# The keys of the second attention, split during the first attention instead of at the second one's start

## The diff under test

The raw keys get memory of their own at the end of the arena, so their load no longer waits for the first attention's end. ScalarE makes the high parts of batches 0 to 3 inside the first attention, and the selector copy after them; GpSimd makes the four low parts there, after that attention's norms and ahead of the adapters' norm. The second attention's norm is cut into pieces of 2, 2 and 4 batches: the first two run between the adapters' outputs of the first group. TensorE does the adapters' outputs of the second group only after the second attention's first stack and first two scores, and VectorE adds them, and takes the third piece's moments, between the second and the third maxima.

```diff
-L1F_WEIGHTS = 18400
+L1A_KEYS = 17952
+L1F_WEIGHTS = 16320
-    PIECES = {3: ((0, 1, 2, 3), (4, 5, 6), (7,))}
+    PIECES = {2: ((0, 1), (2, 3), (4, 5, 6, 7)), 3: ((0, 1, 2, 3), (4, 5, 6), (7,))}
...
 # l0_attention, gpsimd
             norm.gpsimd(pool, g)
+        pool.wait_ge(norm.rstd, NG)
+        for b in range(G):
+            m.early["keys_low"](pool, b)
 # l0_attention, scalar
                 gates(1, b - 2)
+                m.early["keys_high"](act, b - 2)
             if b + AHEAD < NB:
                 keys(b + AHEAD)
+        for b in range(2, G):
+            m.early["keys_high"](act, b)
+        m.early["selectors"](act)
 # adapters, vector
-        outputs(0)
-        next_moments(dve, 0)
-        next_head(dve)
-        outputs(1)
+        if first:
+            following = m.early["queries_norm"]
+            row = lambda b: m.xn_all[:, b, :]
+            outputs(0, (0, 1))
+            following.piece_moments(dve, 0)
+            outputs(0, (2, 3))
+            following.piece_moments(dve, 1)
+            following.piece_scale(dve, 0, row)
+            following.piece_scale(dve, 1, row)
+            m.early["late_update"] = lambda dve: outputs(1)
...
 # adapters, tensor
-        for g in range(NG):
-            outputs(g)
+        turns(0)
+        outputs(0)
+        turns(1)
+        if first:
+            m.early["late_outputs"] = lambda pe: outputs(1)
...
 # l1_attention, sync
-        sp.wait_ge(m.x_done, m.x_at(0, NB))
-        keys(0)
-        keys(1)
+        for b in range(KRING):
+            keys(b)
 # l1_attention, keys_low (GpSimd; was keys in gpsimd, with a wait for q_split)
+    def keys_low(pool, b):
+        pool.wait_ge(k_hi_ready, b + 1)
+        for a in range(2):
+            rows = slice(64 * a + 2 * HD, 64 * a + 3 * HD)
+            pool.tensor_tensor(k_stack[b % KRING][rows, :, :], k_raw[b % 2][rows, :, :], f(k_stack[b % KRING][rows, :, :]), ALU.subtract).then_inc(k_ready, 1)
+        pool.wait_ge(k_ready, 2 * b + 2)
 # l1_attention, gpsimd
-        queries(0)
-        keys(0)
-        queries(1)
-        keys(1)
+        pool.wait_ge(m.x_done, m.x_at(0, NB))
...
+        for b in range(RING):
             values(b)
-            if b + 2 < NB:
-                queries(b + 2)
-                keys(b + 2)
+        norm.piece_gpsimd(pool, 0)
+        norm.piece_gpsimd(pool, 1)
+        queries(0)
+        queries(1)
+        norm.piece_gpsimd(pool, 2)
+        for b in range(2, NB + 2):
...
+            if KRING <= b < NB:
+                pool.wait_ge(q_split, b + 1)
+                keys_low(pool, b)
 # l1_attention, vector
+            if b == 0:
+                m.early["late_update"](dve)
+                norm.piece_moments(dve, 2)
             if b < NB:
                 largest(b, 2)
...
                 largest(b, 3)
+            if b == 0:
+                norm.piece_scale(dve, 2, lambda n: m.xn_all[:, n, :])
 # l1_attention, tensor
                 score(b, i)
+            if t == 1:
+                m.early["late_outputs"](pe)
```

More of the change, by code:

```diff
@@ L654, in route, with outputs @@
                     dve.tensor_tensor(into, down, spread, ALU.mult).then_inc(hidden_ready, 1)
-        def outputs(g):
-            for j in range(G):
+        def outputs(g, places=range(G)):
+            for j in places:
                 b = G * g + j
@@ L673, in vector @@
         route(1)
-        outputs(0)
-        next_moments(dve, 0)
-        next_head(dve)
-        outputs(1)
+        if first:
[8 more added lines that the diff above has]
+            m.early["late_update"] = lambda dve: outputs(1)
+        else:
+            outputs(0)
+            next_moments(dve, 0)
+            next_head(dve)
+            outputs(1)
     def tensor(pe):
@@ L686, in project, with turns @@
                 mm.then_inc(projected, 1)
-        def outputs(g):
+        def turns(g):
             for j in range(G):
@@ L695, in outputs @@
                 mm.then_inc(turned, 1)
+        def outputs(g):
             pe.wait_ge(proj_ready, NB)
@@ L731, in l1_attention @@
     norm = Norm(m, stage)
+    m.used["f"] = L1A_KEYS
+    k_raw = [m.work([P, QUADS, D]) for _ in range(2)]
     m.used["f"] = L1A_ARENA
@@ L738, in l1_attention @@
     q_lo = m.xt_lo[:, :, :, :].rearrange("p c b n -> p (c b n)").rearrange("p (b d) -> p b d", b=NB)
-    k_raw = [m.work([P, QUADS, D]) for _ in range(2)]
     k_stack = [m.work([P, QUADS, D], F32R) for _ in range(KRING)]
@@ L771, in keys @@
             sp.dma_start(k_raw[b % 2][:, :, :], m.dram["l1a_k"][b, :, :].rearrange("p (q n) -> p q n", q=QUADS)).then_inc(k_in[b % 2], 16)
-        sp.wait_ge(m.x_done, m.x_at(0, NB))
-        keys(0)
-        keys(1)
+        for b in range(KRING):
+            keys(b)
         for b in range(NB):
-            if b + 2 < NB:
+            if KRING <= b + 2 < NB:
                 keys(b + 2)
@@ L784, in sync @@
                 sp.dma_start(f(q_stack[b % RING][row:row + 1, :, :]), f(lower[b % 2][4 * a:4 * a + 4, :])).then_inc(row_in, 16)
-    def gpsimd(pool):
[L787 to L796, removed]
+    def keys_low(pool, b):
[4 more added lines that the diff above has]
+        pool.wait_ge(k_ready, 2 * b + 2)
+    def gpsimd(pool):
         def queries(b):
@@ L817, in gpsimd @@
             pool.memset(ones_pad[:, e, HD * e:HD * e + HD], 1.0).then_inc(pads, 1)
-        for b in range(NB):
+        for b in range(RING):
             values(b)
-            if b + 2 < NB:
-                queries(b + 2)
-                keys(b + 2)
-    def head(dve):
-        dve.wait_ge(sel_ready, 1)
-        norm.scale(dve, 0, lambda j: m.xn_all[:, j, :])
+        norm.piece_gpsimd(pool, 0)
[4 more added lines that the diff above has]
+        for b in range(2, NB + 2):
+            if b >= RING + 2:
+                values(b - 2)
+            if b < NB:
+                queries(b)
+            if KRING <= b < NB:
+                pool.wait_ge(q_split, b + 1)
+                keys_low(pool, b)
     def vector(dve, next_moments, next_head):
[L829 to L832, removed]
         def largest(b, i):
@@ L873, in vector @@
                 largest(b, 3)
+            if b == 0:
+                norm.piece_scale(dve, 2, lambda n: m.xn_all[:, n, :])
+                dve.wait_ge(sel_in, 32)
+                m.step(dve.tensor_tensor(scale[:, :], m.tg[:, 1:2], gamma[:, :], ALU.mult))
         following = m.early["norm"]
@@ L880, in vector, with selectors, keys_high, scalar @@
         add(NB - 1)
-    def scalar(act):
+    def selectors(act):
         act.wait_ge(sel_in, 32)
         act.activation(sel[:, :, :, :], sel_raw[:, :, :, :], ACT.Copy).then_inc(sel_ready, 1)
[L886 to L889, removed]
+    def keys_high(act, b):
+        act.wait_ge(k_in[b % 2], 16 * (b // 2 + 1))
+        after(act, lowered, QUADS * (b - KRING + 1))
+        act.activation(k_stack[b % KRING][:, :, :], k_raw[b % 2][:, :, :], ACT.Copy).then_inc(k_hi_ready, 1)
+    def scalar(act):
         def queries(b):
@@ L917, in scalar @@
                 stack(b + 1)
-            if i == 3 and b + 2 < NB:
-                keys(b + 2)
+            if i == 3 and KRING <= b + 2 < NB:
+                keys_high(act, b + 2)
             if b == NB - 1 and i < 3:
@@ L1008, in tensor @@
                 products(*divmod(t - LAG - 2, 2))
-    return {"load": load, "moments": norm.moments, "head": head, "sync": sync, "gpsimd": gpsimd, "scalar": scalar, "vector": vector, "tensor": tensor}
+    m.early["selectors"], m.early["keys_high"], m.early["keys_low"], m.early["queries_norm"] = selectors, keys_high, keys_low, norm
+    return {"load": load, "moments": None, "head": None, "sync": sync, "gpsimd": gpsimd, "scalar": scalar, "vector": vector, "tensor": tensor}
 def in_blocks(bank, n):
@@ L1308, in tensor @@
                 second_products(c - LAG)
-    m.early = {"norm": norm, "weights": first_weights, "high_part": high_part, "low_rows": low_rows, "turn": turn}
+    m.early.update(norm=norm, weights=first_weights, high_part=high_part, low_rows=low_rows, turn=turn)
     return {"load": load, "moments": None, "head": None, "sync": sync, "gpsimd": gpsimd, "scalar": scalar, "vector": vector, "tensor": tensor}
```

## What the kernel has to compute

```python
x = x + jnp.tanh(g_xattn[0]) * _L0_xattn_ref(_layernorm(x), ctx_2048, ...)         # linear attention, 16 heads
x = x + jnp.tanh(g_ffn[0]) * _L0_ffn_ref(_layernorm(x), ...)                        # 8 adapters of rank 16, top 2
x = x + jnp.tanh(g_xattn[1]) * _L1_xattn_ref(_layernorm(x), ctx_2048, ctx_2048, L1_xattn_gamma)

def _L1_xattn_ref(q, k, v, gamma):             # q, k, v: (8, 128, 256); 8 heads of 16 rows
    qh, kh, vh = (t.reshape(B, 8, 16, 256) for t in (q, k, v))
    qk = jnp.einsum('bhdq,bhdl->bhql', qh, kh) * scale
    sm = jax.nn.softmax(qk, axis=-1)
    return gamma * jnp.einsum('bhql,bhdl->bhdq', sm, vh).reshape(B, 128, 256)
```

## The kernel as it stood

| what | value |
|---|---|
| time, median of 3 runs | 529.79 us |
| the profiled execution's own time / its span | 531.87 us / 529.8 us |
| TensorE busy | 401.8 us (76%) |
| VectorE busy | 347.9 us (66%) |
| ScalarE busy | 206.8 us (39%) |
| GpSimd busy | 160.5 us (30%) |
| chain that ended last, by engine | PE 62%, DVE 23%, POOL 4%, issue 4%, ACT 3%, DMA 3% |
| granted TensorE clock, mean | 0.854 of full |

### Its profile

The page is one execution under the profiler, slowest core; times in us unless marked ns, Lnnn a source line. Parts: engine busy times, 40 slices in busy tenths (PEclk is TensorE's granted clock), DMA queues, the critical chain, the costliest instruction groups (busy, mean ns, idle before and its releaser), DMA issues.

```text
span 529.8 us, 6819 instructions
## 1 busy us (share of the span) xinstructions
PE 401.8 (76%) x2572; PEld 308.9 (58%) x2572; DVE 347.9 (66%) x659; ACT 206.8 (39%) x315; POOL 160.5 (30%) x171
## 2 busy tenths in 40 slices
PE   4999685599998979899999999946589982001065
PEld 2566453355554568589989989945478872001064
DVE  2646777747889842345445445586776668999986
ACT  2441024247766542444454454224066524211012
POOL 1000204974763100222122122032323105866510
PEclk9999897559999979889999999978699995555559
DMA  8600200121221001011111210020210000000002
GB/s 264 195 2 1 80 1 0 41 80 42 51 93 35 29 1 37 24 40 44 58 40 46 56 40 1 1 91 2 58 31 1 1 1 0 0 0 1 1 0 79
DMA packets 12390, 20.73 MB, mean 39 GB/s; under 512 B 2010, under 2 KB 6214, under 8 KB 12358
## 3 DMA queue, kind: packets, MB, share of 16 engines
q1 hardware_dynamic: 12358, 20.30, 12.5%
HBM read 19.18 MB, written 1.05 MB: 38 GB/s over the span
## 4 chain that ended last, share of the span: by engine, by line
PE 62%; DVE 23%; POOL 4%; issue 4%; ACT 3%; DMA 3%; SPq 1%; DVEq 0%; ACTq 0%; POOLq 0%
PE banks L1021 12%; PE banks L1023 12%; PE banks L1022 12%; PE banks L989 3%; PE banks L429 3%; DVE xn_all L182 3%; PE banks L450 3%; PE banks L685 2%; DVE stats L171 2%; DVE arena_f L838 2%; PE banks L948 2%; DMA arena_r<-arena_r 2%; PE banks L969 1%; POOL rstd L195 1%; DVE arena_f L1697 1%
## 5 line engine op out<-in xcount | busy, mean ns | idle before, releaser
L1021 PE MATMUL banks<-arena_r 128*128 128x256 f32 x248 | 70.5, 284 | 1.0 <-DVE arena_f L1196 1.0
L1022 PE MATMUL banks<-arena_r 128*128 128x256 f32 x248 | 70.3, 283 | 0.0
L1023 PE MATMUL banks<-arena_r 128*128 128x256 f32 x248 | 70.3, 283 | 0.0
L1103 POOL TENSOR_TENSOR arena_r<-arena_f,arena_r 128x512 fp32r<-128x512 f32 x25 | 33.4, 1335 | 118.3 <-ACT arena_r L1119 118.3
L1185 DVE TENSOR_TENSOR arena_r<-arena_f,arena_r 128x1024 fp32r<-128x1024 f32 x25 | 35.0, 1400 | 51.4 <-ACT arena_r L1143 51.4
L1021 PE MATMUL banks<-xt_hi,arena_r 128*128 128x512 f32 x148 | 62.4, 422 | 8.2 <-DVE xt_lo L231 6.0
L1022 PE MATMUL banks<-xt_lo,arena_r 128*128 128x512 f32 x148 | 61.1, 413 | 0.0
L1023 PE MATMUL banks<-xt_hi,arena_r 128*128 128x512 f32 x148 | 61.1, 413 | 0.0
L838 DVE TENSOR_REDUCE arena_f<-banks 128x4 f32<-128x1024 f32 x32 | 38.6, 1215 | 18.2 <-PE banks L948 18.0
L1021 PEld LDWEIGHTS banks<-arena_r 128*128 128x128 f32 x248 | 47.7, 192 | 2.5 <-DVE arena_f L1196 1.1
L1022 PEld LDWEIGHTS banks<-arena_r 128*128 128x128 f32 x248 | 47.6, 192 | 1.2
(11 more groups left out here) (215 smaller groups left out, 862.2 us busy)
## 6 DMA issues: line engine op xcount, KB each, us to landing
arena_f<-in_l1f_w SPq DMA_DIRECT2D x25, 256.0 KB, 2.6
arena_f<-in_l1a_k SPq DMA_DIRECT2D x8, 512.0 KB, 3.6
arena_f<-in_l2f_w SPq DMA_DIRECT2D x6, 384.0 KB, 3.0
CT<-in_ctx_t SPq DMA_DIRECT2D x2, 512.0 KB, 5.7
X<-in_x SPq DMA_DIRECT2D x2, 512.0 KB, 7.7
CN<-in_ctx SPq DMA_DIRECT2D x1, 1024.0 KB, 11.0
out_x<-X SPq DMA_DIRECT2D x2, 512.0 KB, 3.0
arena_f<-in_l0a_w SPq DMA_DIRECT2D x1, 768.0 KB, 7.8
```

Source lines behind the costliest of these rows:

```text
L1021: pe.matmul(out, ll, rh, start=start, stop=False, skip_group_check=True)
L1022: pe.matmul(out, lh, rl, start=False, stop=False, skip_group_check=True)
L1023: return pe.matmul(out, lh, rh, start=False, stop=stop, skip_group_check=True)
L1103: pool.tensor_tensor(w_lo[c % PARTS][:, :], w[c % WRING][:, :], f(w_hi[c % PARTS][:, :]), ALU.subtract).then_inc(w_lo_ready, 1)
```

## On the chip

The kernel now needs 2.6% more time.

The changed kernel takes 543.63 us (median of 4 runs, 542.8 to 543.97) against 530.48 us of the kernel before: ratio 1.0255, 95% interval 1.0232 to 1.0279. It is slower. The profiled execution has a span of 542.1 us against 529.8 us. Every trace here is of one execution; in the later runs the executions of the kernel before took 529.04 to 535.86 us at mean granted clocks from 0.866 to 0.849, so what a window shows of the clock need not hold in every execution.

A forecast was written before the change was run, and what follows sets the result against it. At the second attention's start the prediction took the chain to run through VectorE and GpSimd, not TensorE. It summed +5.6 - 2.9 = +2.7 us, less a part for the clock, to 532 us, range 527 to 537 us.

The forecast's parts named there:

- The splits would delay the adapters' scaling by some 5.6 us: Adapters' norm: GpSimd's four key splits end near 60.4 us, moving VectorE's scaling from 56.20 to about 61.8 us, without slack.
- the sum only took a part off for it: Whole kernel: the sum of +2.7 us was to be lessened by a part for the clock, given no size.
- The second group's outputs cost about 5 us in their new place: Second attention, between second and third maxima: the adapters' second outputs take about 5 us of TensorE there.
- the first lowering gains 2.9 us: Second attention: without the 6.53 us scaling stall, the first lowering comes at about 101.2 us instead of 104.14 us.
- the forecast sum of +2.7 us: Whole kernel: +5.6 us from the later scaling and -2.9 us at the first lowering, a small slowdown.
- The clock might stay up and give back 3.1 us in the first batches: Two batches between row transfers at 105.34 and 125.84 us: denser start keeps TensorE's clock, up to 3.1 us back, about 529 us.

## Review

### Why the prediction was wrong

The main cause of the slowdown is that the four key splits (GpSimd's low parts of the keys) stand in GpSimd's queue in front of the adapters' norm. VectorE's scaling waited 5.33 us for them, TensorE's clock then stayed low longer, and the adapters' first addition came 7.1 us late, measured from their first moments. With two of the four splits moved into the second attention, the kernel took 536.56 us, ratio 1.0089 instead of 1.0255. The second cause is that the adapters' outputs of the second group, moved between the second and third maxima, ran at the half clock inside the chain: with these outputs put back as well, the kernel took 528.96 us, ratio 0.9938. With the outputs put back alone and all four splits left early it took 536.32 us, ratio 1.0060; so by the whole time either repair takes back more than half of the loss, but 3.9 us of this one lie in the experts' first additions, a stretch whose length is not explained. The rest of the change is thus a small gain of 0.6%; the two orders of work turned it into a loss.

- **The splits would delay the adapters' scaling by some 5.6 us, with no slack behind.** Right, in mechanism and size: 5.41 us, counted from the adapters' first moments. That nothing absorbs it was also shown by the kernel before with eight scratch subtractions in that place (534.23 us, ratio 1.0053): its scaling came 1.16 us later, and its first addition 2.27 us later. Not counted was that the splits also hold up VectorE in the first attention, by 0.48 us.
- **Nothing was added for TensorE's clock behind that stall; the sum only took a part off for it.** The stall left TensorE idle for 6.4 us, and the half clock held over 64 to 76 us; the stretch from the scaling to the first addition grew by 1.68 us. The Trainium skill, TensorE: Matmul & The Clock Gate, section HAM oscillation, describes this chain of events: waits on something else let the clock fall, and the next work starts slow. The windows agree, 0.50 over those 12 us; the kernel before, without that wait, had 0.50 too, but for 6 us, and 0.98 from 68 us.
- **The second group's outputs cost about 5 us in their new place, so the first lowering gains 2.9 us.** This is the step that failed. The 5 us were read where TensorE had the full clock (5.0 us, granted 0.99); in the new place the granted clock was 0.50 and they took 9.2 us. This turned a gain of 2.9 us into a loss of 1.56 us between first addition and first lowering: 4.5 us, the largest part of the 9.6 us between the forecast sum of +2.7 us and the 12.3 us of the traces. The page of the kernel before showed 0.5 for the slice in which the new place lies (93 to 106 us), and it was not used for this term.
- **Neither the place nor the stall alone decides that clock.** Put back behind the stalled routing, the outputs again took 9.3 us at 0.50, and the first lowering moved by only 2.1 us. Left late behind a routing without the stall, they took 9.3 us at 0.50 too. Put back behind a routing without the stall, they took 5.1 us at 1.00, and the first lowering came 7.9 us sooner than with them left late. This is one trace of each, and why the clock fell where it did, in the first of them after 8 us at 1.00, stays open.
- **The clock might stay up and give back 3.1 us in the first batches.** It did not: the two batches took 19.98 us against 20.5.
- **Not foreseen at all:** 2.85 us in the experts' first additions, whose program did not change. Over the eight kernels this stretch takes 56.1 to 60.5 us in one execution each. In the changed kernel a window of 6 us in it (233 to 239 us) had a clock of 0.54; in the kernel before the lowest was 0.72 (224 to 230 us). What sets this is not settled: it is long in kernels with and without the late outputs. So of the 12.3 us by which the traces differ 2.85 are without a proven cause, and 0.7 us more are scatter of the start.

### What to carry to other kernels

Work moved into an idle engine's stream is not free where a short, urgent instruction stands behind it: read when that engine is next needed, and put the long work after that point. Idle GpSimd time is also not free time for VectorE, so look at what VectorE does meanwhile; the same two splits cost 5.6 us in the routing (first addition of the adapters' outputs at 29.82 against 24.23 us from their first moments) and nothing that shows in the second attention. When TensorE's work is moved, price it by the granted clock of its new place, not of the old one, and expect that the move can shift the clock as well.

### What the runs showed of the hardware

While GpSimd subtracted, VectorE's copy of 128x8 elements took 1.80 us instead of 0.17, and products of 128x32 elements took 1.7 to 2.4 us instead of 0.19; each seems held until a GpSimd instruction ends, whatever its own size. Not all are held: between two of them eight small search and replace instructions (MATCH_VALUE_LOAD, MATCH_REPLACE8) took their usual 0.08 and 0.16 us while the subtractions went on. And GpSimd's subtraction of 16x1024 elements took 1.97 us with one tensor as both inputs and 2.42 us with two different ones; the runs don't say whether the shared input or the memory makes that difference.
